# Attention heads: three of four row maxima ahead of the low half of P on VectorE

### What is the reference?

```python
def _L0_attn_ref(x, w_qkv, w_out, q_norm_w, k_norm_w):
    B, T, C = x.shape          # 1, 512, 512
    H = 16
    D = C // H
    qkv = x @ w_qkv.T
    q, k, v = jnp.split(qkv, 3, axis=-1)
    ...
    q = _rmsnorm(_rope(q), q_norm_w)
    k = _rmsnorm(_rope(k), k_norm_w)
    scale = 1.0 / np.sqrt(D)
    attn = jnp.einsum('bqhd,bkhd->bhqk', q, k) * scale
    causal = jnp.tril(jnp.ones((T, T), dtype=bool))
    attn = jnp.where(causal[None, None], attn, -jnp.inf)
    attn = jax.nn.softmax(attn, axis=-1)
    out = jnp.einsum('bhqk,bkhd->bqhd', attn, v).reshape(B, T, C)
    return out @ w_out.T
```

### Which lines change?

In head h, VectorE takes the first three maxima of head h + 2 ahead of the low half of P of head h, and the fourth behind it. Nothing else is changed.

```diff
             for h in range(H):
                 if h + 1 < H:
                     keep_m(h + 1)
+                if h + 2 < H:
+                    for k in range(3):
+                        s_maximum(h + 2, k)
                 low_p(h)
                 if h + 2 < H:
-                    for k in range(4):
-                        s_maximum(h + 2, k)
+                    s_maximum(h + 2, 3)
                     high_m(h + 2)
```

### Where does the old version spend its time?

How to read it: one execution, slowest core, us unless ns; L and a number is a source line. 1 busy time by engine, 2 the same in 40 slices (tenths; PEclk the granted TensorE clock), 3 DMA queues, 4 the chain that set the end, 5 groups by cost and what they waited for, 6 DMA issues and landing times.

```text
span 1520.7 us, 23821 instructions
## 1 busy us (share of the span) xinstructions
PE 1476.6 (97%) x7382; PEld 685.0 (45%) x7382; DVE 880.9 (58%) x1898; ACT 594.1 (39%) x1129; POOL 147.5 (10%) x248
## 2 busy tenths in 40 slices
PE   9999999999999999999999999999999999987799
PEld 5444444444444444444444444444444444445443
DVE  2487887777544554554554355666664554668643
ACT  1845544444312444443232223444433221268531
POOL 0111111111000000000000000000000002254300
PEclk9999999999999999999999999999999999999999
DMA  8276666566434333231112313333322123000100
GB/s 319 77 186 181 191 184 183 145 154 156 118 90 105 97 98 109 97 97 54 48 50 68 104 63 104 103 98 103 103 71 81 48 76 98 1 1 9 22 1 28
DMA packets 150320, 149.13 MB, mean 98 GB/s; under 512 B 87680, under 2 KB 87936, under 8 KB 150272
## 3 DMA queue, kind: packets, MB, share of 16 engines
q1 hardware_dynamic: 150000, 147.46, 33.6%
q0 software_dynamic: 272, 1.05, 0.2%
HBM read 105.48 MB, written 25.17 MB: 86 GB/s over the span
## 4 chain that ended last, share of the span: by engine, by line
PE 84%; DVE 7%; ACT 4%; issue 2%; POOL 1%; DMA 0%; DVEq 0%; ACTq 0%; POOLq 0%
PE banks L1424 83%; DVE aw L1273 1%; POOL ea L588 1%; ACT h L850 0%; ACT qu L621 0%; ACT qu L847 0%; PE banks L1658 0%; DVE ea L1067 0%; DVE ea L1156 0%; DVE pn L907 0%; ACT ea L657 0%; ACT ea L651 0%; DVE rb L1039 0%; ACT pn L645 0%; DVE ea L1296 0%
## 5 line engine op out<-in xcount | busy, mean ns | idle before, releaser
L1424 PE MATMUL banks<-qu,pt 128*128 128x512 f16 x2304 | 530.7, 380 | 5.9 <-DVE qu L1058 3.4
L1424 PE MATMUL banks<-ah,pn 128*128 128x512 f16 x2304 | 528.8, 379 | 2.3 <-DVE ah L1087 2.1
L1424 PEld LDWEIGHTS banks<-qu,pt 128*128 128x128 f16 x2304 | 225.0, 98 | 281.2 <-DVE ea L1067 5.4
L1424 PEld LDWEIGHTS banks<-ah,pn 128*128 (+1 forms) x2304 | 223.2, 98 | 280.0 <-issue 14.9
L701 ACT ACTIVATE ea<-banks,st 128x512 f32<-128x512 f32 x192 | 149.2, 777 | 508.0 <-DVE st L1077 508.0
L1087 DVE SCALAR_TENSOR_TENSOR ah<-ea,st,ah 128x512 f16<-128x512 f32 x192 | 144.4, 752 | 151.6 <-ACT ah L706 151.6
L1075 DVE TENSOR_REDUCE st<-banks 128x1 f32<-128x512 f32 x192 | 132.5, 690 | 110.6 <-PE banks L1424 110.6
L706 ACT ACTIVATE ah<-ea,st 128x512 f16<-128x512 f32 x192 | 138.6, 722 | 81.6 <-DVE st L1085 81.6
L1424 PE MATMUL banks<-pn 128*128 128x512 f16 (+1 forms) x608 | 163.1, 424 | 2.5 <-DVE pn L907 1.0
L1090 DVE SCALAR_TENSOR_TENSOR acc<-ea,st,acc 128x512 f32<-128x512 f32 x192 | 143.3, 746 | 0.0
L1424 PE MATMUL banks<-hs,wr 128*128 128x512 f16 x576 | 129.2, 379 | 0.2
(11 more groups left out here) (234 smaller groups left out, 1056.1 us busy)
## 6 DMA issues: line engine op xcount, KB each, us to landing
pt<-pt_scratch SPq DMA_DIRECT2D x128, 256.0 KB, 2.6
wr<-weight_units SPq DMA_DIRECT2D x84, 256.0 KB, 2.6
cx<-in_ctx SPq DMA_DIRECT2D x64, 256.0 KB, 2.9
pt_scratch<-pt SPq DMA_DIRECT2D x64, 256.0 KB, 2.9
weight_units<-wr SPq DMA_DIRECT2D x28, 256.0 KB, 2.9
cx<-in_wqkv_t SPq DMA_DIRECT2D x24, 256.0 KB, 2.7
cx<-in_w_t SPq DMA_DIRECT2D x24, 256.0 KB, 2.7
cx<-in_w SPq DMA_DIRECT2D x24, 256.0 KB, 2.7
```

Source lines behind the costliest of these rows:

```text
L1424: return pe.matmul(o, w, r, start=start, stop=stop, **kw)
```

### What were the times without the change?

| quantity | value |
|---|---|
| time, median of 3 runs | 1522.47 us (1522.41 to 1524.07) |
| the profiled execution's own time | 1522.47 us |
| span of the profile | 1520.7 us |
| PE busy | 1476.6 us (97%) |
| DVE (VectorE) busy | 880.9 us (58%) |
| ACT (ScalarE) busy | 594.1 us (39%) |
| POOL (GpSimd) busy | 147.5 us (10%) |
| mean granted TensorE clock | 0.995 |

### Did it help?

The edit hardly moved the run time (+0.4%).

The changed kernel takes 1529.31 us (median of 5 runs, 1526.26 to 1530.13), the kernel before 1522.47 us (median of 5, 1520.60 to 1524.07): a ratio of 1.004, with a 95% interval of 1.0025 to 1.0055. It is slower by 0.4%: little, but the interval lies clear of 1.

A forecast was written before the change was run, and what follows sets the result against it. VectorE was taken to set the pace of the head stage. Waits for GpSimd of 8.6 us in 13 heads and 0.5 in the first, less 3.1 us of present waits, gave +6.0 us: 1528.5 us, range 1521.5 to 1533.5.

The forecast's parts named there:

- The direction and the mechanism: Head stage: slower, chance 0.75, because VectorE's moved low half of P waits for GpSimd's running subtraction.
- The gross term: Head stage: waits of VectorE's low half for GpSimd, 8.6 us over 13 heads and 0.5 in the first.
- The even 0.66 a head: Each of 13 heads: the low half's estimated wait for GpSimd, halved because a wait also lengthens the period.
- What goes off: Head stage: present waits of small VectorE operations for GpSimd disappear, some 3.1 us in four places.
- What order alone gives: Head stage: no operation removed, no idle time filled, products for three maxima already there; so 0 by order alone.
- TensorE's clock: Head stage: TensorE idles more per head, so a lower granted clock in places may add a little.
- The rival: Head stage: running GpSimd operation only slows VectorE's subtraction, the present four waits go; about 1519.5 us; no separate chance given.

### Why was the prediction right?

**Main cause.** The three maxima put in front delay VectorE's low half of P by 1.3 us, onto GpSimd's subtraction for the same head. The two hardly overlap: whichever started first finishes, the other does nearly all its work behind it (a VectorE low half of 0.69 us ended 0.55 us behind GpSimd's end). Where the low half comes just ahead instead, GpSimd is held and VectorE's next small operation waits for it. VectorE has no spare time in a head but, in most, 0.49 us of waiting for TensorE, so its holds lengthen every head. With the changed order and GpSimd's subtraction moved out of the way by one added wait the 14 head periods took 56.2 us instead of 62.8; with the old order and GpSimd's moved onto the low half they took 63.2 instead of 56.6. So the meeting costs, and the order alone doesn't.

**What bounds the stage.** The prediction said that VectorE sets the pace, gapless but for 0.49 us a head. So it is: with GpSimd's subtraction cut from 768 to 128 columns in the old order, which takes nothing from VectorE but its holds, the 14 head periods were 3.3 us shorter, 2.9 of them holds (the kernel by the medians 4.5 us faster; the rest does not lie in the heads of the profiled executions).

**The direction and the mechanism** held: the moved low half should wait for GpSimd's running subtraction. The prediction had this from three kinds of rows of the kernel before: a 128x4 operation of 1.08 us that ended with GpSimd's, a GpSimd operation of 2.08 us behind a low half just started, and maxima that ran through. The Trainium skill, "SBUF — State Buffer", section "Who interferes with whom", states the same rule: the engines share a pair of ports, which a VectorE operation with two SBUF inputs contends for with a GpSimd operation that reads SBUF, and the one that starts first has it for the whole instruction. The trace agrees, but for some 0.14 us of overlap, with 2.04 us for 0.69 against a running GpSimd operation and 1.88 for 1.64 the other way. The section also has it that a VectorE reduction, or an operation with at most one SBUF input outside a few fast modes, does not contend; the trace agrees, with a copy out of PSUM that kept its 0.43 us inside GpSimd's 1.64 and a maximum that kept its 0.42 us inside 1.88.

**The gross term**, all waits of the low half for GpSimd, was 9.1 us (0.66 in each of 13 heads, 0.5 in the first). Summed over the rows of the changed kernel, what is above 0.69 us for the low half and 0.18 us for the small ones is 10.1 us: 5.0 on the low halves, 5.0 on the high halves of the maxima, small operations that the prediction did not count among the held ones. The even 0.66 a head did not come about. A head that is held for 1.35 us is so long that the next comes nearly free, 0.08 us, and then 1.26 and 0.08 again; later the low half slips ahead of GpSimd in some heads and the high half pays 0.98 or 1.10 instead. The mean of the alternating pairs is what the estimate gave; that the other heads came out alike, 0.72 us in the mean of all 14, is luck as far as the prediction goes.

**What goes off** was put at 3.1 us; the rows of the kernel before add to 3.3, of which 3.1 in four long ones. In the changed kernel the two of these that were low halves of the maxima are short, but the high half of heads 0 and 13 is held again, and for longer (1.16 and 1.28 us for 0.60 and 1.03); that is counted in the 10.1.

**What order alone gives** was put at 0, and is 0.12 us a head in VectorE's favour, 1.7 us in 14. In the kernel before the first maximum starts 0.73 us behind the low half (1374.72 to 1375.45); in the changed one the fourth starts 0.60 behind it (1365.63 to 1366.23), its row overlapping the one in front. This is the term the prediction lacked. The rows of the changed kernel:

```profile
1365.63 0.68 DVE L1296 TENSOR_TENSOR h<-pn,h 128x512 f16<-128x512 f32 x1
1366.23 0.42 DVE L1273 TENSOR_REDUCE aw<-banks 128x1 f32<-128x256 f32 x1
```

**TensorE's clock** was named as a small addition. The granted clock of the stretch from 1380 to 1410 us was 1.00 before and 0.89 after, a part of it at the lower level of 1.2 GHz. Over all the heads the changed kernel has four stretches of 3 to 4 us at that level, the kernel before two, and each begins behind an idle time of TensorE (from 1384 to 1386 us, for one, it was busy for 0.07 us). VectorE's waits for TensorE went from 4.7 us to 5.9 us, and all that are above 0.49, or stand in other places, fall in or right behind such a stretch. Together: 10.1 - 3.3 - 1.7 + 1.2 = 6.3 us, against 6.17 measured in the stage. The median of the runs moved by 6.84, and the forecast was 6.0. That it came so near is in part luck: the gross term was 1.0 us too small and the clock's part was left at nothing in the sum, and the missing 1.7 us of the order made up for most of both.

**The rival** was that a running GpSimd operation only slows the subtraction. It would have given 1519.5 us. It is out by the low halves of 1.14 to 1.50 us, each ending some 0.55 us behind GpSimd, when GpSimd's subtraction was moved onto them in the order of before: a row that is only slowed would not end at a fixed distance behind GpSimd's end whatever the start.

The 2.4 us by which the profiled execution reached the heads earlier go with the clock: over the six traces the two that have a granted clock of 0.93 from 900 to 925 and from 1300 to 1325 us reached the heads at 1366.1 and 1366.3 us, the four with 1.00 there between 1363.9 and 1364.6. Left open: what decides whether an execution falls to the lower clock there, and the 0.7 us between the stage's growth and that of the medians, which is less than the 3.5 us over which five executions of one kernel spread.

### What carries over to other kernels?

Before an operation of VectorE with two SBUF inputs is moved, lay GpSimd's timeline beside the place where it will come: here moving it cost nothing by itself, and the rest of GpSimd's running operation where the two met. Look for the meetings in the durations (0.18 us operations that take 1.08), since no wait is shown. In a loop paced by VectorE, a hold lengthens the pass and shifts the next meeting, so estimate the mean over two passes rather than one.

### What did the runs show that was not expected?

- The holds alternate: 1.35, 0.08, 1.26 and 0.08 us in heads 2 to 5, for a mean of 0.69, close to the 0.66 of the even estimate.
- The high half of the maxima, with one SBUF input of 128x4, is held as the two-input operations are: 1.16 us for 0.18. The Trainium skill, "SBUF — State Buffer", section "Who interferes with whom", says that such an operation can run in a mode that takes the shared ports too and then contends; the trace agrees.
- A low half of P right behind a maximum lets the next maximum start 0.60 us behind it, while behind one that follows the copy it starts after 0.73. The Trainium skill, "VectorE: DVE Perf Modes", section "Two Vector instructions with no wait between them", says that an instruction waits for all earlier ones when its input or output starts in another group of 32 partitions than the last use of that memory. The copy starts at partition 96 and the rest at 0: by that rule, before the change the low half has to wait for the copy and the first maximum for the low half, after it only the first maximum for the copy. The 0.12 us a head agree; no run isolates it.
- Cutting GpSimd's subtraction to a sixth of its columns from the third head on, with the order of before, gave 4.5 us, though GpSimd was busy for only 10% of the span.
- When VectorE's low half starts first, GpSimd's operation grows by some 0.14 us less than what is left of VectorE's row (0.24 us with 0.39 left, 0.44 with 0.58 left). In the other direction it is the same: a held low half ends 0.55 us, not 0.69, behind GpSimd's end.
